# Row transposes placed behind the sums, and the far sums transposed directly ahead of the first layer

## The edit

The list of transposes is now built once (`TURNED`). From step 42 of the first chunk on, and in all of the others, a transposition of rows moves from its own step to the next step at which sums run, or at which a layer runs, if that one has no other yet and lies at least 8 steps ahead of the first use. VectorE's reductions, which had stood at every second group of sums, stand at the steps of sums that have a transposition, or that come more than 11 steps behind the last reduction. `turn_far` moves from step 4 to step 8, where the first layer begins, and the first layer waits for its result only ahead of the first block that reads it.

```diff
+TURN_AT, LAYER_AT = 8, (8, 12, 16)
+def _transposes():
+    at = {}
+    for c in range(CHUNKS):
+        if c == 0:
+            first = [k * (k - 1) // 2 + k // 4 for k in range(KP)]
+            wanted = [(0, 0, 0), (0, 0, 1)] + [(first[k] + max(0, k - 2), 0, k + 1) for k in range(1, 9)]
+            wanted += [(42 + 8 * (k - 10), 0, k) for k in range(10, KP)]
+        else:
+            wanted = [(4 + 5 * (k - TWICE) if k < 13 else 30 + 8 * (k - 13), c, k) for k in range(TWICE, KP)]
+        if c + 1 < CHUNKS:
+            wanted += [(126 + 8 * k if c == 0 else 100 + 10 * k, c + 1, k) for k in range(TWICE)]
+        ends = sorted({due(c, end - 1) for _, end in GROUPS} | set(LAYER_AT if c else ()))
+        for n, tc, tk in wanted:
+            free = [e for e in ends if e >= n and (c, e) not in at]
+            needed = NEAR_AT[tc][min(r for r in range(NR) if tk in STEPS[r])] if tc == c else NS
+            if (c > 0 or n >= 42) and free[0] <= needed - 8:
+                n = free[0]
+            at.setdefault((c, n), []).append((tc, tk))
+    return at
...
-    for _first, _end in GROUPS[1::2]:
-        _n = due(_c, _end - 1)
+    _at = 0
+    for _n in sorted({due(_c, _end - 1) for _, _end in GROUPS} & set(range(NS))):
         _made = [_b for _b in range(NB) if FAR_AT[_c][_b] <= _n - 2 and (_c, _b) not in VECTOR_AT]
-        if _made and FAR_AT[_c][_made[-1]] > _n - 6:
-            VECTOR_AT[_c, _made[-1]] = _n
+        if (TURNED.get((_c, _n)) or _n > _at + 11) and _made and FAR_AT[_c][_made[-1]] > _n - 6:
+            VECTOR_AT[_c, _made[-1]] = _at = _n
...
-        out += [(c, k) for k in range(TWICE, KP) if n == (4 + 5 * (k - TWICE) if k < 13 else 32 + 8 * (k - 13))]
...
-TURN_AT, LAYER_AT = 4, (8, 12, 16)
...
-                pe.wait_ge(far_ready, c + 1)
                 wait_slot(PIECE_SLOT[c, 0])
                 wait_slot(PIECE_SLOT[c, 2])
...
                     for j in range(NZALL - 1):
+                        if m == 0 and j == NZ - 1:
+                            pe.wait_ge(far_ready, c + 1)
                         last = nc.tensor.matmul(piece_bank(c, m), w1_sb[:, j, m * P:(m + 1) * P], z[:, j, :],
```

More of the change, by code:

```diff
@@ L97, with q_place, transposes_before @@
 GROUPS = [(first, min(first + GROUP, NR)) for first in range(0, NR, GROUP)]
+def q_place(c, k):
+    return c % 2 * TWICE + k if k < TWICE else TWICE + k
+TURN_AT, LAYER_AT = 8, (8, 12, 16)
[18 more added lines that the diff above has]
+    return at
+TURNED = _transposes()
+def transposes_before(c, n):
+    return TURNED.get((c, n), [])
 VECTOR_AT = {}
@@ L125 @@
         SCALAR_ADDED[_c, _b] = SCALAR_ADDED.get(_last, 0) + (not _v)
[L127 to L142, removed]
-        out += [(c, k) for k in range(TWICE, KP) if n == (4 + 5 * (k - TWICE) if k < 13 else 32 + 8 * (k - 13))]
-    if c + 1 < CHUNKS:
-        out += [(c + 1, k) for k in range(TWICE) if n == (126 + 8 * k if c == 0 else 100 + 10 * k)]
-    return out
 SLOT_OF, TURN_SLOT, PIECE_SLOT, FREED = {}, {}, {}, []
-TURN_AT, LAYER_AT = 4, (8, 12, 16)
 def _slots():
```

## What the kernel has to compute

```python
e = jnp.stack([tbl_0[ids[:, 0]], ..., tbl_39[ids[:, 39]]], axis=1)    # (2048, 40, 64)
p, q = e[:, rowidx], e[:, colidx]                                     # 780 pairs i < j
z = jnp.einsum('bie,fie,bif->bi', p, param, q)                        # (2048, 780)
h = jnp.concatenate([z, dense_ctx], axis=1)
h = jnp.maximum(h @ W_top1 + b_top1, 0.0)                             # 796 -> 512
h = jnp.maximum(h @ W_top2 + b_top2, 0.0)                             # 512 -> 256
y = h @ W_top3                                                        # 256 -> 1
```

## The kernel as it stood

| what | value |
|---|---|
| median of 3 runs | 1257.35 us |
| the profiled execution, time / span | 1258.27 us / 1256.5 us |
| TensorE matmuls busy | 1182.4 us, 94% |
| VectorE busy | 996.7 us, 79% |
| ScalarE busy | 763.5 us, 61% |
| GpSimd busy | 604.7 us, 48% |
| granted TensorE clock, mean | 0.995 of full speed |
| TensorE waiting for products of VectorE at the two-matmul steps (L555, L569) | 15.1 us |
| TensorE waiting for gathered rows, all near the start | 47.3 us |
| reductions on VectorE (L501) | 91 |

### One profiled run, no edit

The page is one execution under the profiler, slowest core; times in us unless marked ns, Lnnn a source line. Parts: engine busy times, 40 slices in busy tenths (PEclk is TensorE's granted clock), DMA queues, the critical chain, the costliest instruction groups (busy, mean ns, idle before and its releaser), DMA issues.

```text
span 1256.5 us, 20582 instructions
## 1 busy us (share of the span) xinstructions
PE 1182.4 (94%) x6000; PEld 411.1 (33%) x6000; DVE 996.7 (79%) x874; ACT 763.5 (61%) x5493; POOL 604.7 (48%) x646
## 2 busy tenths in 40 slices
PE   0577999999999999999999999999999999999998
PEld 0222333333333333333333333333334333333333
DVE  0299999998827999999945999999971999999970
ACT  0101985545712898988622598989821489888841
POOL 7777777777726777525224777715422620000000
PEclk9889999999999999999999999999999999999999
DMA  7122333232312333212211333322211221111000
GB/s 218 26 68 60 78 78 78 69 77 69 88 29 57 78 78 77 68 47 68 76 29 41 78 78 77 78 56 68 71 51 26 57 62 51 51 59 52 18 2 2
DMA packets 42944, 78.41 MB, mean 62 GB/s; under 512 B 15168, under 2 KB 15184, under 8 KB 42640
## 3 DMA queue, kind: packets, MB, share of 16 engines
q1 hardware_dynamic: 22320, 56.08, 15.0%
q0 software_dynamic: 20480, 21.01, 8.4%
q10 hardware_dynamic: 32, 0.01, 0.0%
HBM read 76.65 MB, written 0.01 MB: 61 GB/s over the span
## 4 chain that ended last, share of the span: by engine, by line
PE 87%; POOL 4%; issue 4%; DVE 4%; DMA 1%; SPq 1%; ACT 0%; DVEq 0%
PE t_ps L555 36%; PE z_ps L581 18%; PE t_ps L569 17%; PE t_ps L618 7%; PE x_ps L532 3%; POOL near_rows L338 2%; PE t_ps L631 2%; DVE far_product L492 2%; POOL rows L342 2%; PE t_ps L548 1%; DVE product L477 1%; PE t_ps L556 1%; DVE zb L501 1%; SPq L297 1%; PE t_ps L570 0%
## 5 line engine op out<-in xcount | busy, mean ns | idle before, releaser
L477 DVE TENSOR_TENSOR product<-t_ps,q 128x1024 f32<-128x1024 f32 x504 | 597.6, 1217 | 135.5 <-PE t_ps L556 134.8
L381 ACT ACTIVATE far_product<-far_product 128x64 f32<-128x64 f32 x2640 | 631.9, 242 | 112.1 <-DVE far_product L492 110.3
L342 POOL DMA_INDIRECT rows<-tbl,ids_sb x512 | 483.1, 944 | 370.4 <-PE x_ps L532 220.4
L555 PE MATMUL t_ps<-q,w 64*128 64x512 f32 x1008 | 520.3, 620 | 11.7 <-DVE far_product L492 6.7
L556 PE MATMUL t_ps<-q,w 64*128 64x512 f32 x1008 | 521.9, 621 | 0.0
L381 ACT ACTIVATION_READ_ACCUMULATOR far_product<-far_product 128x1 f32 x2640 | 497.0, 188 | 0.0
L492 DVE TENSOR_TENSOR far_product<-t_ps,near_rows 128x1024 f32<-128x1024 f32 x256 | 310.9, 1215 | 78.3 <-PE t_ps L570 78.3
L569 PE MATMUL t_ps<-wf,q 64*128 64x512 f32 x512 | 273.8, 616 | 7.3 <-DVE far_product L492 3.7
L570 PE MATMUL t_ps<-wf,q 64*128 64x512 f32 x512 | 274.5, 618 | 0.0
L555 PEld LDWEIGHTS t_ps<-q,w 64*128 64x128 f32 x1008 | 166.9, 187 | 305.4 <-issue 162.9
L581 PE MATMUL z_ps<-product,ones 128*32 128x512 f32 x2096 | 254.8, 599 | 0.0
(11 more groups left out here) (39 smaller groups left out, 304.8 us busy)
## 6 DMA issues: line engine op xcount, KB each, us to landing
w<-w_steps SPq DMA_DIRECT2D x68, 512.0 KB, 3.6
wf<-w_far SPq DMA_DIRECT2D x64, 256.0 KB
rows<-tbl,ids_sb POOLq DMA_INDIRECT x512
near_rows<-tbl,ids_sb POOLq DMA_INDIRECT x128
w_sb<-w SPq DMA_DIRECT2D x1, 1792.0 KB, 12.2
z_pack<-h SPq DMA_DIRECT2D x48, 8.0 KB
z_pack<-dense_t SPq DMA_DIRECT2D x4, 128.0 KB, 7.3
w_sb<-w SPq DMA_DIRECT2D x1, 512.0 KB, 12.5
```

What stands on the lines that cost most here:

```text
L342: nc.gpsimd.indirect_dma_start(rows[:, s, t, h * E:(h + 1) * E], None, tables[f], bass.IndirectOffsetOnAxis(idx, axis=0)).then_inc(rows_in ...
L381: last = nc.scalar.activation(products[:, j, :], products[:, j, :], ACT.Copy, accum_out=sums[:, j:j + 1])
L477: nc.vector.tensor_tensor(product[:, count % R_SLOTS, :, :], t_ps[:, SLOT_OF[c, n] % T_SLOTS, :, :], by, ALU.mult)\
L555: nc.tensor.matmul(out[:, 0, :], ws[0:64, :], x[0:64], start=True, stop=True)
```

## Forecast, written ahead of the run

TensorE was taken as the bound from the first quarter on, as long as VectorE keeps up. Edges -11.4, tail -1.3 and VectorE waits +3 gave -9.7 us, so 1247.6 us, range 1243 to 1254 us.

## On the chip

New time over old: 1.0083, so slower.

The changed kernel takes 1268.19 us, the median of 4 runs (1266.96 to 1268.59), against 1257.21 us for the kernel before on the same chip (4 runs). The ratio is 1.0083, with a 95% interval of 1.0065 to 1.0100: 11 us slower, where 9.7 us faster had been forecast.

What follows compares the result with a forecast made beforehand.

Steps and rivals of the forecast that it cites:

- Edges of a lone transposition: Row transpositions alone between two-matmul steps: 0.78 us, 0.19 us of it shape change; behind sums about 0.59 us.
- From the list to the path: TensorE bounds from the first quarter on, so shortening its list shortens the time: 60 x 0.19 = 11.4 us less.
- VectorE's extra reductions: About 15 more reductions at 1.21 us; VectorE level or just behind TensorE, 3 us of waits, mostly first chunk.
- the first term: About 60 row transpositions moved behind sums each save 0.19 us of shape change: 11.4 us less on the path.
- The way to the other side: VectorE sets the pace; 15 more reductions (18 us) outweigh 12.7 us saved: about 1262 us; slower by over 0.2%: 0.08.
- The tail: First layer in the tail waited 1.4 us for the far sums' copy; three 0.43 us blocks fill it: 1.3 us less.
- The seams: Three inner seams: nothing counted, since the first layer waits there for packed rows or a product anyway.

## Looking back

### Why the prediction was wrong

The main cause of the 11 us: the change puts transpositions of rows directly behind the sums, where VectorE has run dry and waits for TensorE's next matmuls (0.91 us behind a sum alone, 1.41 us when a transposition follows the sum). There the 0.58 us of a transposition lie on the path in full. Two to four steps behind a sum TensorE was partly waiting for VectorE anyway, and a transposition could partly hide in that. From step 42 of the first chunk and step 24 of the others there are 60 transpositions; 59 of them stand directly behind a sum in the changed kernel, 47 of them newly. Those that had stood one step or five steps behind a sum lost nothing by it, as 6 steps took 8.3 us with them too; those that had stood two or three steps behind lost about 0.3 us each. Moving these 60 three steps later, with all else of the change left in, took the kernel from 1268.19 to 1251.47 us, below the 1257 us before.

- **Edges of a lone transposition, 0.19 us each.** The forecast read from TensorE's starts that a lone transposition takes 0.78 us of its list and one behind a sum 0.59 us. As a reading of the list this holds: behind a sum of the changed kernel it took 0.58 us (starts at 463.68 and 464.26 us). The Trainium skill, TensorEngine Tiling (Array Packing), section Key Properties, says that a change of the tiling mode drains TensorE; the 0.09 to 0.10 us at each edge agree with that, but they don't show it as the reason, for the distance is 0.53 us also behind a wait without any change of shape (starts at 459.63 and 460.16 us). About 60 transpositions were said to move, and 59 do; but three of them had stood directly behind a sum before and could save no edge, and nine move near the layers, so that 47 are newly behind a sum in the steps in between.
- **From the list to the path: the step that failed.** The forecast took TensorE as the bound, as its matmuls were busy 94% and it was listed as waiting only 15.1 us for VectorE, and counted each 0.19 us as saved. But a stretch of 6 steps with its sums holds 7.2 us of TensorE's list (1.86 us sums, ten starts at 0.43 us, two at 0.53 us) and takes 7.70 us: 0.48 us come from two waits for products and from the longer distance behind each. A lone transposition in the middle adds 0.78 us to the list and takes up those waits, 0.30 us in all, which gives the 8.00 us measured. Behind the sum it adds 0.58 us and takes up none, 8.28 us, against 8.29 to 8.38 us measured. The cheaper list was the dearer path. What the three slots of PSUM do in this is read from the traces; no run changed their number.
- **VectorE's extra reductions.** About 15 were forecast and 18 came. The forecast saw VectorE level with TensorE at 10.2 to 10.6 us for 8 steps and took 3 us for that. Added alone to the kernel before they cost 1.7 us, and next to nothing in the changed kernel, as going back to 91 there left it at 1268.73 us. Seeing that the two engines were level should have undone the first term: where two engines take turns in waiting, work taken from one need not save anything.
- **The way to the other side.** The forecast named as its strongest rival that 18 us of reductions would go into TensorE's waits, to about 1262 us. The direction was right and the mechanism not: with the reductions put back to 91 the loss stayed.
- **The tail.** 1.3 us less was forecast for the later wait for the far sums; the tail became 1.65 us shorter, and 1.57 us with the later turning of the far sums alone. The mechanism was right and the size 0.3 us too small.
- **The seams.** Nothing was counted for the later turning of the far sums between two chunks, and with it alone a chunk took 295.25 instead of 295.00 us: right within 0.3 us.

The parts add up. By the starts of the sums in the two traces the later steps (from step 42 of the first chunk, 24 of the others) lost 12.3 us: 1.4 us in the first chunk, 4.2 us in each of the next two and 2.5 us in the last, which has the fewest transpositions. The three seams, from the last sums of a chunk to step 24 of the next, gave back 1.0 us, the tail 1.65 us, and the start cost 0.2 us. That is 9.8 us, the difference of the two spans.

### What to carry to other kernels

Where two engines pass work through a few buffers and take turns in waiting, first find in every repeated stretch who waits where, and put extra work on an engine only where it is the one that waits: here TensorE's transposition two to four steps behind a sum, VectorE's reduction behind the sums. The distance between starts tells this; the busy share and the list of waits did not tell it here. Before a small saving on one engine's list is counted, compare the list's own sum for one stretch with the time that the stretch takes: the difference is slack that the saving will vanish into, or that a better place can use.

### What was not expected

- TensorE's waits for a free slot, which make a stretch of 6 steps without a transposition 0.48 us longer, are not in the idle times: the list of waits had 15.1 us before and 17.2 us for the two-matmul steps after, while 9.8 us were lost.
- A wait cost more than its length here: behind waits of 0.12 and 0.17 us the next distance between starts was 0.53 instead of 0.43 us, though the shape stayed the same.
- The three steps by which 60 pieces of 0.6 us each move decide over 1.3% of the time of the kernel (1268.19 against 1251.47 us), with the same instructions on every engine.
- With the reductions left as they were and the transpositions in the middle the kernel took 1248.48 us, the lowest time of this study.
